# Second layer of a three-layer block: separate PSUM banks for exponentiated scores, normalised rows on ScalarE, a new order

## The chip, the cores and the metric

The kernel runs on one core of one Trainium2 chip. Times are device microseconds of that core, smaller is better.

## What is computed

`x` has 32 batches of 256 rows of 256 features, `ctx` 32 batches of 120 rows. Three residual layers follow one another; the change touches the second only. Cut to what matters:

```
x = x + tanh(g) * cross_attention_0(layernorm(x), ctx)                 # first layer
x = x + tanh(g) * recurrent_cell(layernorm(x))                         # its end is done in the second layer
# second layer, 16 heads of 16
q, k, v = layernorm(x) @ wq + bq, ctx @ wk + bk, ctx @ wv + bv
logits = q k^T / 4 + (mask - 1) * 1e9
out = (softmax(logits) * group_prob) @ v
x = x + tanh(g) * (out @ wo + bo)
# third layer: self-attention plus a mixture of experts
```

## The kernel before, in words

Each engine has its own program, an order written out by hand, and they meet through semaphores. A layer is a loop over steps, one batch per step, as a software pipeline: in a step, `m` is the batch whose attention starts, `l = m - 1` the one whose attention ends, `n = m + 1` the one whose queries, keys and values are made, `p = m + 2` the one whose rows are normalised. The layers are parted by a drain of all engines. Each engine's `second_layer` is its list for one step; a wait holds everything behind it on that engine.

Attention works on head pairs, 8 units a batch. In the second layer each unit is seen twice:
- `tops(u)`, u = 0 to 7: scores with queries on the partitions (a mask matmul and two of 240 columns), of which VectorE's `maximum(u)` (L1084) takes row maxima. From the first four comes the first `shift_half`, from the others the second: the negated maxima, transposed on TensorE, copied by ScalarE (`shift_half_turned`, L805) and moved by a DMA (`move_half`, L810) into four spare rows of `q_stack`.
- `second(u)`, called a pass here: the scores again with keys on the partitions, now with the shift (two matmuls of 256 columns, `stacked`, and a bf16 mask matmul of 512, `masked`), of which ScalarE's `exponential(u)` (L783) makes `probs`, and VectorE's `group(u)` (L1129) the product with `prob_k`. `products(u)` multiplies units u and u + 1 with the values into `o_ps`.

Before, `tops` and `second` share the two PSUM banks `score`, by u % 2. So a score waits for the exponential that last read its bank where the pass before it came from the other kind, and the other way round. The banks `dense` are used by the first and the third layer only. A step does units 4 to 7 of `l` and 0 to 3 of `m`; the end of a batch is: copies of `o_ps` (`attended_half`, att_t, L800), transposes (L1673), `attended` on VectorE (L1139, L1141), `turn_back` (L1449), the copy att_n (L815), the projection, `add_bias`, `add_rows` (y).

Queries and keys are split in a high part (ScalarE, `high`, L752) and a low one (VectorE, `queries_low`, `keys_low`, L1059). SyncE stores them to DRAM (L432: three q_d copies, three k_d copies) and, when all have landed, loads the stacks of the next step (q_stack L445, k_stack L448).

GpSimd finishes the first layer's recurrent cell for batch p: `before_tanh` (L547), `gated_previous` (L552), `after_tanh` (L560) give x2, whose statistics VectorE takes (`stats_of`, L1041 to L1047). GpSimd raises var + eps to -1/2 (`spread_root`, L624), VectorE makes (x - mean) * rstd (`normalised`, L1051), and TensorE transposes the rows at the start of the next step (`turn_rows`, L1449). GpSimd also issues the loads of hx and x_in (`load_x`, L503, L507), context (L514), masks, prob_k (L608) and residual (L616), in its list's order.

TensorE's order in a step before: turn_rows, tops 0 1, queries, tops 2 3, keys, passes 4 5, products 2, first shift, passes 6 7, tops 4, products 4, tops 5 6, products 6, tops 7, att_t tile 0, passes 0 1, att_t tile 1, values, second shift, pass 2, turn_back, pass 3, projection, products 0.

Of the kernel before, what the change touches and what calls it, by code (L numbers as in the profile page):

```python
# [11 lines left out]
ALU = mybir.AluOpType  # L12
# [67 lines left out]
def flamingo_block(nc, io, out, B):  # L80
    ctx = ExitStack()
    with ctx:
# [67 lines left out]
        rstd = sb("rstd", [P, QT])  # L150
        stats1 = sb("stats1", [P, QT, 6])
# [109 lines left out]
        xn_ready = signal("xn_ready", 1, 1, 1)  # L261
        mask_q_ready = signal("mask_q_ready", 1, 1, 0)
# [235 lines left out]
        def _(pool):  # L498
# [228 lines left out]
        def _(act):  # L727
# [43 lines left out]
            def exponential(L, m, u):  # L771
                at = probs[0:KQ[L], u % NPR, :]
                if L == 0:
                    act.wait_ge(clipped.sem, clipped.at(0, m, u + 1))
                    act.activation(at, at, ACT.Exp, scale=SCALE).then_inc(probs_ready.sem, 1)  # L775
                    return
                act.wait_ge(scores_made.sem, scores_made.at(L, m, u + 1))
                if u >= NPR:

                    act.wait_ge(pv_made.sem, pv_made.at(L, m, u - NPR + 1))  # L780
                else:
                    act.wait_ge(pv_made.sem, pv_made.at(L, m - 1, NU[L] + u - NPR + 1))
                act.activation(at, score[0:KQ[L], u % 2, :], ACT.Exp, scale=SCALE).then_inc(probs_ready.sem, 1)  # L783
# [73 lines left out]
            def second_layer(slot, m, n, l, r, p):  # L857
                if n is not None:
                    rows_turned(1, n)
                    high(1, n, q_made, qh_ready, qhl, 1, "bq", S)  # L860
                    high(1, n, k_made, kh_ready, khl, 0, "bk", S2)
                if l is not None:
                    exponential(1, l, 4)
                    exponential(1, l, 5)
                if m is not None:
                    shift_half_turned(1, m, 0)
                if l is not None:
                    exponential(1, l, 6)
                if m is not None:
                    move_half(1, slot, m, 0)  # L870
                if l is not None:
                    exponential(1, l, 7)
                if p is not None:
                    previous_tanh(p)
                if l is not None:
                    attended_half(1, l, 0)
                    attended_half(1, l, 1)
                if m is not None:
                    exponential(1, m, 0)
                    exponential(1, m, 1)  # L880
                    shift_half_turned(1, m, 1)
                if l is not None:
                    turned_back(1, l)
                if m is not None:
                    exponential(1, m, 2)
                    exponential(1, m, 3)
                    move_half(1, slot, m, 1)
# [99 lines left out]
        def _(dve):  # L987
# [182 lines left out]
            def normalised(L, p):  # L1170
                dve.wait_ge(rstd_ready.sem, rstd_ready.at(L, p))
                dve.wait_ge(xt_made.sem, xt_made.at(L, p - 1))
                normal(xn, x2 if L == 1 else x_in, mv, rstd).then_inc(xn_ready.sem, 1)
# [62 lines left out]
            def second_layer(slot, m, n, l, r, p):  # L1236
                if m is not None:
                    maximum(1, m, 0)
                    maximum(1, m, 1)
                    maximum(1, m, 2)  # L1240
                    maximum(1, m, 3)
                if n is not None:
                    queries_low(1, n)
                if m is not None:
                    shift_half(1, m, 0)
                if l is not None:
                    group(1 - slot, l, 4)
                    group(1 - slot, l, 5)
                if n is not None:
                    keys_low(1, n)  # L1250
                if l is not None:
                    group(1 - slot, l, 6)
                if m is not None:
                    maximum(1, m, 4)
                if l is not None:
                    group(1 - slot, l, 7)
                if m is not None:
                    maximum(1, m, 5)
                    maximum(1, m, 6)
# [7 lines left out]
                if p is not None:  # L1267
                    stats_of(1, p)
                if m is not None:
                    group(slot, m, 0)  # L1270
                    group(slot, m, 1)
                if p is not None:
                    normalised(1, p)
# [4 lines left out]
                if m is not None:  # L1278
                    group(slot, m, 2)
                if l is not None:  # L1280
                    add_rows(1, l)
                if m is not None:
                    group(slot, m, 3)
# [143 lines left out]
        def _(pe):  # L1427
# [113 lines left out]
            def tops(L, slot, m, u, l=None):  # L1541
# [6 lines left out]
                if u < 2 or u in (half, half + 1) and l is not None:  # L1548
# [44 lines left out]
            def stacked(L, slot, u):  # L1593

                kq = KQ[L]
                j, kt = unit(L, u)
                for par in range(2):
                    ins = mm(score[0:kq, u % 2, par * S:(par + 1) * S],
# [4 lines left out]
            def masked(slot, u):  # L1603
                return mm(score[0:S2, u % 2, :].rearrange("p (a q) -> p a q", a=2), identb[0:S2, 0:S2],
# [30 lines left out]
            def second(L, slot, m, u, before):  # L1635
# [7 lines left out]
                if i < 2 and before is not None:  # L1643
# [143 lines left out]
            def second_layer(slot, m, n, l, r, p):  # L1787
                if n is not None:
                    turn_rows(1, n)
                if m is not None:  # L1790
                    tops(1, slot, m, 0, l)
                    tops(1, slot, m, 1, l)
                if n is not None:
                    queries(1, n)
# [3 lines left out]
                if n is not None:  # L1798
                    keys(1, n)
                if l is not None:  # L1800
                    second(1, 1 - slot, l, 4, m)
                    second(1, 1 - slot, l, 5, m)
                    products(1, 1 - slot, l, 2)
                if m is not None:
                    shift_half(1, m, n, l, 0)
                if l is not None:
                    second(1, 1 - slot, l, 6, m)
                    second(1, 1 - slot, l, 7, m)
                if m is not None:
                    tops(1, slot, m, 4, l)  # L1810
                if l is not None:
                    products(1, 1 - slot, l, 4)
                if m is not None:
                    tops(1, slot, m, 5, l)
                    tops(1, slot, m, 6, l)
                if l is not None:
                    products(1, 1 - slot, l, 6)
# [4 lines left out]
                if m is not None:  # L1822
                    second(1, slot, m, 0, m)
                    second(1, slot, m, 1, m)
                if l is not None:
                    turn_attended_tile(1, l, m, 1)
                if n is not None:
                    vals(1, n)
                if m is not None:
                    shift_half(1, m, n, l, 1)  # L1830
                    second(1, slot, m, 2, m)
                if l is not None:
                    turn_back(1, l, m)
                if m is not None:
                    second(1, slot, m, 3, m)
# [3 lines left out]
                if m is not None:  # L1839
                    products(1, slot, m, 0)  # L1840
# [208 lines left out]
```

## Time and profile before

| | us |
|---|---|
| median of 3 runs | 2685.8 (2685.15 to 2692.43) |
| the profiled execution | 2692.68 |
| its span, first to last instruction | 2691.0 |
| first, second, third layer in the trace, about | 0 to 920, 920 to 1645, 1645 to 2691 |

Over the whole span TensorE's matmuls are busy 94%, VectorE 76%, ScalarE 49%, GpSimd 40%. The span's first and last instruction lie inside the execution that is timed, which is 1.7 us longer. PE is TensorE, PEld its weight loads, DVE VectorE, ACT ScalarE, POOL GpSimd, SP SyncE; a queue has a q behind its engine. A busy TensorE counts matmuls with modelled ends, so a full busy share does not say that the array streams at its peak.

### The profile page before, as it was taken

The page shows a single profiled execution, that of the slowest core. Times are in us where ns is not written, and L with a number is a line of the kernel's source. Part 1 is how long each engine was busy: PE and PEld are TensorE (multiplying, and loading weights), DVE is VectorE, ACT ScalarE, POOL GpSimd, SP SyncE. Part 2 cuts the span into 40 slices and gives each one's busy share as a digit, 9 for nine tenths or more (in the row PEclk, how much of TensorE's full clock was granted, in tenths as well). Part 3 has the DMA queues.
Part 4 walks back from the last instruction along what each step waited for, and adds up shares of the span by engine and source line. Part 5 has one row for each costly group of instructions (what it writes and reads, how often), then busy time and mean ns, then how long its engine had stood idle before and what let it go on. Part 6 is the DMA issues. An engine that isn't in the chain of part 4 may idle for free.

```text
span 2691.0 us, 62132 instructions
## 1 busy us (share of the span) xinstructions
PE 2520.9 (94%) x18696; PEld 1978.5 (74%) x18696; DVE 2057.7 (76%) x4792; ACT 1306.3 (49%) x2826; POOL 1074.7 (40%) x1173
## 2 busy tenths in 40 slices
PE   5999999999999489999999995999999999999998
PEld 3788888888887366666666663777777777777775
DVE  6788788888885188888888884777777777777775
ACT  2444444454444134444444442566566666566564
POOL 4354454554543456555555530222323222323222
PEclk7999999999999799999999997999999999999998
DMA  5655545555452267666666662444544444444441
GB/s 159 172 146 139 155 137 151 145 139 160 136 151 67 76 201 212 197 204 187 194 192 187 188 183 71 119 137 122 135 125 122 121 136 124 136 127 121 123 128 55
DMA packets 266444, 388.91 MB, mean 145 GB/s; under 512 B 76456, under 2 KB 226624, under 8 KB 254080
## 3 DMA queue, kind: packets, MB, share of 16 engines
q1 hardware_dynamic: 231952, 296.70, 38.9%
q0 software_dynamic: 28672, 86.28, 11.5%
q10 hardware_dynamic: 5744, 4.98, 0.6%
q8 instruction: 40, 0.66, 0.1%
q14 instruction: 36, 0.29, 0.0%
HBM read 218.51 MB, written 166.20 MB: 143 GB/s over the span
## 4 chain that ended last, share of the span: by engine, by line
PE 86%; issue 4%; DVE 4%; ACT 3%; POOL 2%; DMA 1%; SPq 0%; ACTq 0%; DVEq 0%; POOLq 0%
PE dense L1437 25%; PE score L1437 22%; PE work L1437 18%; PE o_ps L1437 11%; PE work L1449 3%; PE work L1673 2%; PE work L1585 2%; PE dense L1673 1%; DVE by_layer L1129 1%; DVE top L1084 1%; ACT probs L783 1%; ACT att_t L800 1%; ACT att_n L815 1%; ACT shift_t L805 1%; PE dense L1449 0%
## 5 line engine op out<-in xcount | busy, mean ns | idle before, releaser
L1084 DVE TENSOR_REDUCE top<-score 128x4 f32<-128x480 f32 (+1 forms) x1024 | 664.8, 671 | 249.6 <-PE score L1437 242.2
L783 ACT ACTIVATE probs<-score 128x512 f32<-128x512 f32 (+1 forms) x768 | 436.9, 596 | 285.2 <-PE score L1437 198.9
L1437 PE MATMUL dense<-parts_w,turned_parts 128*128 128x512 f32 (+1 forms) x1920 | 497.1, 379 | 0.0
L1437 PE MATMUL score<-k_stack,q_stack 96*128 96x240 f32 (+1 forms) x1536 | 481.6, 390 | 8.9 <-DMA k_stack<-k_d 4.8
L1437 PE MATMUL score<-q_stack,k_stack 100*120 100x256 f32 (+1 forms) x2048 | 443.4, 315 | 6.4 <-DVE top L1084 2.0
L1437 PEld LDWEIGHTS score<-q_stack,k_stack 100*120 100x120 f32 (+1 forms) x2048 | 330.0, 187 | 82.7 <-issue 30.7
L1437 PEld LDWEIGHTS dense<-parts_w,turned_parts 128*128 128x128 f32 x1920 | 317.1, 190 | 50.3 <-issue 13.2
L1437 PEld LDWEIGHTS score<-k_stack,q_stack 96*128 96x128 f32 x1536 | 293.8, 196 | 76.1 <-issue 29.2
L1437 PE MATMUL dense<-turned_parts,parts_w 128*128 128x256 f32 x2304 | 310.1, 287 | 7.7 <-POOL turned_parts L542 7.7
L1437 PEld LDWEIGHTS dense<-turned_parts,parts_w 128*128 128x128 f32 x2304 | 287.0, 191 | 8.5 <-POOL turned_parts L542 8.5
L624 POOL TENSOR_TENSOR rstd<-var_eps,neg_half 128x2 f32<-128x2 f32 x96 | 83.3, 867 | 360.7 <-DVE var_eps L1047 360.7
L1437 PE MATMUL o_ps<-probs,vx 128*32 128x256 f32 (+1 forms) x3072 | 218.0, 392 | 4.1 <-ACT probs L775 4.1
L1437 PE MATMUL score<-mask_q,identb 128*128 128x480 bf16 x512 | 194.2, 379 | 27.7 <-issue 13.5
L800 ACT ACTIVATE att_t<-o_ps 128x512 f32<-128x512 f32 x192 | 114.1, 595 | 190.6 <-PE o_ps L1437 166.6
L1115 DVE SCALAR_TENSOR_TENSOR probs<-score,mask_k 120x512 f32<-120x512 f32 x256 | 170.6, 688 | 42.0 <-PE score L1437 40.8
L1129 DVE TENSOR_TENSOR by_layer<-probs,prob_k 120x512 f32<-120x512 f32 x256 | 191.6, 770 | 13.7 <-ACT probs L783 12.5
L775 ACT ACTIVATE probs<-probs 120x512 f32<-120x512 f32 x256 | 156.6, 629 | 72.9 <-DVE probs L1115 68.7
L805 ACT ACTIVATE shift_t<-work 16x256 fp32r<-16x256 f32 x192 | 70.1, 365 | 205.8 <-PE work L1585 205.8
L752 ACT ACTIVATE qhl<-work,col_bq 128x256 fp32r<-128x256 f32 x192 | 80.6, 471 | 111.8 <-PE work L1437 110.3
L582 POOL TENSOR_TENSOR by_layer<-by_layer,y 128x512 f32<-128x512 f32 x32 | 55.3, 1728 | 199.2 <-ACT y L922 199.2
L1437 PE MATMUL work<-w_wo,att_n 128*128 128x256 f32 x512 | 126.2, 390 | 7.9 <-ACT att_n L815 7.9
L1437 PEld LDWEIGHTS o_ps<-probs,vx 128*32 128x32 f32 (+1 forms) x3072 | 73.9, 109 | 79.9 <-issue 24.8
(154 smaller groups left out, 4490.9 us busy)
## 6 DMA issues: line engine op xcount, KB each, us to landing
q_d<-qhl SPq DMA_DIRECT2D x288, 256.0 KB, 3.4
q_stack<-q_d SPq DMA_DIRECT2D x96, 768.0 KB, 5.7
k_d<-khl SPq DMA_DIRECT2D x96, 256.0 KB, 2.5
k_stack<-k_d SPq DMA_DIRECT2D x64, 384.0 KB, 7.9
k_d<-khl SPq DMA_DIRECT2D x192, 120.0 KB, 3.8
k_stack<-k_d SPq DMA_DIRECT2D x128, 180.0 KB, 6.0
x_d<-y SPq DMA_DIRECT2D x64, 256.0 KB, 2.2
x_in<-x_d POOLq DMA_DIRECT2D x64, 256.0 KB, 5.4
```

The source lines that it names most:

```text
L624: pool.tensor_tensor(rstd[:], var_eps[:], neg_half[:], ALU.pow).then_inc(rstd_ready.sem, 1)
L752: act.activation(part[:, 0, k, 0:N], work[:, bk, k * S:k * S + N], ACT.Identity, bias=col[f"{b}{L}"][:, k:k + 1]).then_inc(ready.sem, 1)
L775: act.activation(at, at, ACT.Exp, scale=SCALE).then_inc(probs_ready.sem, 1)
L783: act.activation(at, score[0:KQ[L], u % 2, :], ACT.Exp, scale=SCALE).then_inc(probs_ready.sem, 1)
L800: act.activation(att_t[:, 2 * g:2 * g + 2, :], o_ps[:, g, :], ACT.Copy).then_inc(att_t_ready.sem, 1)
L805: act.activation(shift_t[0:H, g, :], work[0:H, 1, 0:S], ACT.Copy).then_inc(shift_t_ready.sem, 1)
L1084: dve.tensor_reduce(top[:, t, heads * j:heads * (j + 1)], score[:, u % 2, 0:heads * keys].rearrange("p (h k) -> p h k", h=heads), AX.X, AL ...
L1115: dve.scalar_tensor_tensor(probs[0:S2, u % NPR, :].rearrange("p (a q) -> p a q", a=2), score[0:S2, u % 2, :].rearrange("p (a q) -> p a q", ...
L1129: dve.tensor_tensor(probs_g[0:S2, u % NPR, :].rearrange("p (a q) -> p a q", a=2), probs[0:S2, u % NPR, :].rearrange("p (a q) -> p a q", a= ...
L1437: return pe.matmul(dst, lhs, rhs, start=start, stop=stop, skip_group_check=True)
L1449: ins = pe.transpose(dst[:, k * S + t * P:k * S + (t + 1) * P], src[:, t, k * P:(k + 1) * P], ident[:])
L1673: ins = pe.transpose(dst[:, g * P:(g + 1) * P], att_t[:, g, t * P:(t + 1) * P], ident[:])
```

## The change

In the second layer:
- `second` writes the banks `dense` and `exponential` reads them; `tops` keeps `score`. Each kind waits for its own reader of two units before.
- `normalised(1, p)` moves from VectorE to the end of ScalarE's step, as x * rstd + shift_x. GpSimd makes shift_x = -mean * rstd with two more instructions around the power.
- `load_x` and `load_ctx` go ahead of `spread_root` on GpSimd; `load_group` and `load_residual` go ahead of `load_mask`.
- ScalarE, VectorE and TensorE get a new order in a step. TensorE's: pass 4, products 2, pass 5, tops 0 1, pass 6, turn_rows, tops 2 3, queries, tops 4, pass 7, tops 5, keys, tops 6, first shift, products 4 6, tops 7, att_t tile 0, values, pass 0, att_t tile 1, passes 1 2, second shift, pass 3, turn_back, products 0, projection. VectorE's: group 4, maximum 0 1, group 5, maximum 2 3, first shift, maximum 4, queries_low, groups 6 7, maximum 5, keys_low, maximum 6 7, attended tile 0, second shift, attended tile 1, groups 0 1, stats_of, groups 2 3, values, add_bias, add_rows.

The diff, cut to its core (the lists of TensorE and VectorE stand above):

```diff
             def spread_root(L, p):
                 pool.wait_ge(var_ready.sem, var_ready.at(L, p))
+                if L == 1:
+                    pool.sem_inc(passed, 1)
+                    pool.wait_ge(xn_ready.sem, xn_ready.at(1, p - 1))
+                    pool.sem_inc(passed, 1)
+                    pool.tensor_scalar(less[:], mv[:, :, 0], -1.0, None, ALU.mult).then_inc(root_made.sem, 1)
+                    pool.tensor_tensor(rstd[:], var_eps[:], neg_half[:], ALU.pow).then_inc(root_made.sem, 1)
+                    pool.wait_ge(root_made.sem, root_made.at(1, p))
+                    pool.tensor_tensor(shift_x[:], less[:], rstd[:], ALU.mult).then_inc(rstd_ready.sem, 1)
+                    return
                 pool.tensor_tensor(rstd[:], var_eps[:], neg_half[:], ALU.pow).then_inc(rstd_ready.sem, 1)
...
                 if p is not None:
                     after_tanh(p)
+                if ahead is not None:
+                    load_x(1, ahead)
+                if p is not None:
+                    load_ctx(1, p)
                     spread_root(1, p)
-                    load_ctx(1, p)
                 if n is not None:
                     keys_mask(1, 1 - slot, n)
+                    load_group(1 - slot, n)
+                if m is not None:
+                    load_residual(1, m)
                 if p is not None:
                     load_mask(1, p)
-                if m is not None:
-                    load_residual(1, m)
-                if ahead is not None:
-                    load_x(1, ahead)
-                if n is not None:
-                    load_group(1 - slot, n)
...
             def exponential(L, m, u):
+                banks = dense if L == 1 else score
...
-                act.activation(at, score[0:KQ[L], u % 2, :], ACT.Exp, scale=SCALE).then_inc(probs_ready.sem, 1)
+                act.activation(at, banks[0:KQ[L], u % 2, :], ACT.Exp, scale=SCALE).then_inc(probs_ready.sem, 1)
...
+            def normalised(p):
+                act.wait_ge(rstd_ready.sem, rstd_ready.at(1, p))
+                act.wait_ge(xt_made.sem, xt_made.at(1, p - 1))
+                for t in range(QT):
+                    ins = act.activation(xn[:, t, :], x2[:, t, :], ACT.Identity, bias=shift_x[:, t:t + 1],
+                                         scale=rstd[:, t:t + 1])
+                ins.then_inc(xn_ready.sem, 1)
...
             def second_layer(slot, m, n, l, r, p):
-                if n is not None:
-                    rows_turned(1, n)
-                    high(1, n, q_made, qh_ready, qhl, 1, "bq", S)
-                    high(1, n, k_made, kh_ready, khl, 0, "bk", S2)
                 if l is not None:
                     exponential(1, l, 4)
                     exponential(1, l, 5)
-                if m is not None:
-                    shift_half_turned(1, m, 0)
+                if n is not None:
+                    rows_turned(1, n)
                 if l is not None:
                     exponential(1, l, 6)
-                if m is not None:
-                    move_half(1, slot, m, 0)
-                if l is not None:
-                    exponential(1, l, 7)
+                if n is not None:
+                    high(1, n, q_made, qh_ready, qhl, 1, "bq", S)
                 if p is not None:
                     previous_tanh(p)
+                if l is not None:
+                    exponential(1, l, 7)
+                if n is not None:
+                    high(1, n, k_made, kh_ready, khl, 0, "bk", S2)
+                if m is not None:
+                    shift_half_turned(1, m, 0)
+                    move_half(1, slot, m, 0)
...
                     shift_half_turned(1, m, 1)
+                    move_half(1, slot, m, 1)
                 if l is not None:
                     turned_back(1, l)
                 if m is not None:
                     exponential(1, m, 2)
                     exponential(1, m, 3)
-                    move_half(1, slot, m, 1)
+                if p is not None:
+                    normalised(p)
...
                 half = NH[L]
-                if u < 2 or u in (half, half + 1) and l is not None:
+                if L == 1:
+                    pe.wait_ge(tops_read.sem, tops_read.at(1, m, u - 1) if u > 1 else tops_read.at(1, m - 1, NU[1] + u - 1))
+                elif u < 2 or u in (half, half + 1) and l is not None:
...
-                if i < 2 and before is not None:
+                if L == 1:
+                    pe.wait_ge(probs_ready.sem,
+                               probs_ready.at(1, m, u - 1) if u > 1 else probs_ready.at(1, m - 1, NU[1] + u - 1))
+                elif i < 2 and before is not None:
```

## Rows read from the trace of the kernel before

**Rows 1.** Windows: stretch, its length, busy us of PE, PEld, DVE, ACT, POOL, clock, DMA.
```profile
982.00:1588.00 606.00, 570.36 (x4488) 398.21 (x4484) 517.56 (x1127) 264.46 (x537) 327.41 (x371) 1.00 0.68 196
```

**Rows 2.** Timeline of PE: transposes of the normalised rows, first and last of that stretch.
```profile
982.45 0.66 PE L1449 MATMUL work<-ident,xn 128*128 128x128 f32 x4
...
1588.47 0.66 PE L1449 MATMUL work<-ident,xn 128*128 128x128 f32 x4
```

**Rows 3.** Waits, 1100 to 1521: who waited for whom, us in total, times, longest.
```profile
PEld score L1437 <- ACT probs L783: 12.6, 20, 0.7
...
PEld work L1437 <- ACT att_n L815: 11.3, 19, 0.6
...
PEld o_ps L1437 <- DVE by_layer L1129: 6.0, 11, 0.6
PE score L1437 <- ACT probs L783: 5.5, 20, 0.3
...
PE work L1437 <- ACT att_n L815: 4.4, 19, 0.2
PE o_ps L1437 <- DVE by_layer L1129: 4.3, 12, 0.4
```

**Rows 4.** Chain of waits, 1299.9 to 1343: start, us, what; x6 is two scores.
```profile
1299.95 0.65 PE work L1673 x4
...
1320.99 0.66 PE work L1673 x4
...
1329.92 0.87 PE score L1437 x6
```

**Rows 5.** Timeline of one step, PE: turn_rows, passes 4 and 5, then products 2.
```profile
1308.22 0.66 PE L1449 MATMUL work<-ident,xn 128*128 128x128 f32 x4
...
1313.10 0.47 PE L1437 MATMUL score<-q_stack,k_stack 100*120 100x256 f32 x2
...
1313.41 0.38 PE L1437 MATMUL score<-mask_k,identb 120*120 120x512 bf16 x1
...
1313.86 0.38 PE L1437 MATMUL score<-mask_k,identb 120*120 120x512 bf16 x1
...
1314.17 0.64 PE L1437 MATMUL o_ps<-by_layer,vx 120*32 120x256 f32 x8
```

**Rows 6.** Groups by line, 1100 to 1521: busy us, mean ns of one, idle before.
```profile
L624 POOL TENSOR_TENSOR rstd<-var_eps,neg_half 128x2 f32<-128x2 f32 x20 | 24.3, 1213 | 50.4 <-DVE var_eps L1047 50.4
L1051 DVE TENSOR_SCALAR xn<-xn,mv,rstd 128x256 f32<-128x256 f32 x38 | 23.9, 668 | 1.2
...
L752 ACT ACTIVATE qhl<-work,col_bq 128x256 fp32r<-128x256 f32 x38 | 16.0, 471 | 44.2 <-PE work L1437 44.2
...
L503 POOL DMA_DIRECT2D hx<-hx_d x19 | 13.8, 728 | 0.0
...
L590 POOL TENSOR_SCALAR mask_q<-mask_i 128x240 bf16<-128x240 int32 x20 | 7.8, 388 | 22.1 <-PE score L1437 22.1
```

**Rows 7.** Timeline around that step: a shift's move, keys_low, the issues of k_stack.
```profile
1305.11 0.64 ACTq L810 DMA_DIRECT2D q_stack<-shift_t  x1
...
1315.71 0.59 DVE L1059 SCALAR_TENSOR_TENSOR khl<-work,col_bk,khl 128x120 fp32r<-128x120 f32 x2
...
1320.36 0.87 SPq L448 DMA_DIRECT2D k_stack<-k_d  x2
```

**Rows 8.** DMA issues, 1100 to 1521: count, KB each, median us to landing.
```profile
k_stack<-k_d SPq DMA_DIRECT2D x40, 180.0 KB, 5.9
...
x_d<-xn SPq DMA_DIRECT2D x19, 256.0 KB, 2.4
```

**Rows 9.** DMA issues, 1315 to 1345, one store that met other transfers.
```profile
x_d<-xn SPq DMA_DIRECT2D x1, 256.0 KB, 5.3
```

**Rows 10.** Windows of one step: last two columns are DMA share and GB/s.
```profile
1310.00:1319.00 9.00, 8.77 (x76) 6.35 (x75) 7.53 (x17) 5.00 (x11) 4.80 (x6) 1.00 0.92 289
1321.00:1326.00 5.00, 4.78 (x30) 3.43 (x30) 4.50 (x15) 1.77 (x4) 2.49 (x3) 1.00 0.89 221
```

More of the change, by code:

```diff
@@ L1236, in second_layer @@
             def second_layer(slot, m, n, l, r, p):
+                if l is not None:
+                    group(1 - slot, l, 4)
                 if m is not None:
@@ L1239, in second_layer @@
                     maximum(1, m, 1)
+                if l is not None:
+                    group(1 - slot, l, 5)
+                if m is not None:
                     maximum(1, m, 2)
                     maximum(1, m, 3)
+                    shift_half(1, m, 0)
+                    maximum(1, m, 4)
                 if n is not None:
                     queries_low(1, n)
-                if m is not None:
[L1245 to L1250, printed above, removed]
                 if l is not None:
                     group(1 - slot, l, 6)
-                if m is not None:
-                    maximum(1, m, 4)
-                if l is not None:
                     group(1 - slot, l, 7)
@@ L1258, in second_layer @@
                     maximum(1, m, 5)
+                if n is not None:
+                    keys_low(1, n)
+                if m is not None:
                     maximum(1, m, 6)
@@ L1272, in second_layer @@
                 if p is not None:
-                    normalised(1, p)
+                    stats_of(1, p)
+                if m is not None:
+                    group(slot, m, 2)
+                    group(slot, m, 3)
                 if n is not None:
@@ L1596, in stacked @@
                 j, kt = unit(L, u)
+                banks = dense if L == 1 else score
                 for par in range(2):
-                    ins = mm(score[0:kq, u % 2, par * S:(par + 1) * S],
+                    ins = mm(banks[0:kq, u % 2, par * S:(par + 1) * S],
                              k_stack[0:SHIFTED, slot, par, j * KN[L] + kt * P:j * KN[L] + kt * P + kq], q_stack[0:SHIFTED, slot, j, :],
@@ L1787, in second_layer @@
             def second_layer(slot, m, n, l, r, p):
-                if n is not None:
-                    turn_rows(1, n)
+                if l is not None:
+                    second(1, 1 - slot, l, 4, m)
+                    products(1, 1 - slot, l, 2)
+                    second(1, 1 - slot, l, 5, m)
                 if m is not None:
@@ L1792, in second_layer @@
                     tops(1, slot, m, 1, l)
+                if l is not None:
+                    second(1, 1 - slot, l, 6, m)
                 if n is not None:
-                    queries(1, n)
+                    turn_rows(1, n)
                 if m is not None:
@@ L1798, in second_layer @@
                 if n is not None:
[L1799 to L1808, printed above, removed]
+                    queries(1, n)
                 if m is not None:
@@ L1811, in second_layer @@
                 if l is not None:
-                    products(1, 1 - slot, l, 4)
+                    second(1, 1 - slot, l, 7, m)
                 if m is not None:
                     tops(1, slot, m, 5, l)
+                if n is not None:
+                    keys(1, n)
+                if m is not None:
                     tops(1, slot, m, 6, l)
+                    shift_half(1, m, n, l, 0)
                 if l is not None:
+                    products(1, 1 - slot, l, 4)
                     products(1, 1 - slot, l, 6)
@@ L1829, in second_layer @@
                 if m is not None:
+                    second(1, slot, m, 0, m)
+                if l is not None:
+                    turn_attended_tile(1, l, m, 1)
+                if m is not None:
+                    second(1, slot, m, 1, m)
+                    second(1, slot, m, 2, m)
                     shift_half(1, m, n, l, 1)
-                    second(1, slot, m, 2, m)
+                    second(1, slot, m, 3, m)
                 if l is not None:
@@ L1834, in second_layer @@
                 if m is not None:
-                    second(1, slot, m, 3, m)
+                    products(1, slot, m, 0)
                 if l is not None:
```

29 lines of the change are left out of this document (9 added, 20 removed).

## The prediction, as it was put on record

> **What bounds the kernel now.** I read the windows first. In the steady part of the second layer the granted clock is 1.00, the higher of TensorE's two levels (2.4 GHz), and TensorE is busy 570.36 of 606 us; VectorE is busy 517.56, ScalarE 264.46, GpSimd 327.41 [rows 1]. That stretch holds 28 steps, one batch each, counted by the transposes of the normalised rows that open them: 606.0 us between the first and the last of them [rows 2], so 21.64 us a step. TensorE bounds the layer, but not as tightly as its busy share says: 35.6 us of the stretch (1.27 us a step) are idle, and since a matmul's end is modelled, the weight loads show better where the head of its stream really stood. The reader is to see in the waits that three causes stand out, all of them another engine's result: the exponential that frees a score bank (5.5 us by the matmuls, 12.6 by the weight loads, over 20 steps), the copy att_n (4.4 and 11.3 over 19), and the product with prob_k (4.3 and 6.0) [rows 3]. The cleanest step, from one transpose of att_t to the next one a step later, takes 21.04 us [rows 4], so about 0.6 us of a mean step is scatter on top.
>
> **The change, part by part.** All sums are per step; about 30 steps count (28 between the two rows, and most of two more at the ends).
>
> 1. *Exponentiated scores in the two dense banks.* Today tops(4) needs the bank that pass 6 wrote, and waits for its exponential. With banks of its own, a maximum's score waits for the maximum two before it, and a pass waits for the exponential two before it, each with several matmul groups between. The wait [rows 3] goes: 0.28 us by the matmuls, 0.63 by the weight loads. The matmul's figure takes the drain of the last matmul as work, the load's counts time in which the array still worked, so they are the two ends; I take the middle, 0.45.
> 2. *products(0) between turn_back and the projection.* The copy att_n then runs beside the 16 matmuls of products(0). The wait goes: 4.4/20 = 0.22 to 11.3/20 = 0.57, middle 0.40. If VectorE brings groups 0 and 1 late, that cover is gone and the wait stands at products(0) instead. The two other waits of this stretch stay: the last copy of att_t is still covered by one score only, and the second shift copy by one pass only.
> 3. *Normalised rows off VectorE.* Two instructions of 0.668 us [rows 6] leave VectorE, 1.34 of its 517.56/28 = 18.5 us; it is not the bound, so alone this is worth nothing, but the groups that TensorE waits for come earlier: of 0.22 to 0.30 us [rows 3] I take 0.20 as gone. On ScalarE two activations come in; nearest row, the biased 128x256 one, 0.471 us [rows 6], so 0.94, on an engine with half its time idle. They stand last in its step, ahead of the next exponentials, which is a new wait: behind it queue exp(4) and exp(5) of the next step, and for those the group products and passes six and seven.
> 4. *GpSimd.* Beside the power (1.213 us) come two multiplications of 128x2. Their price isn't in the trace: the nearest rows are the mask (0.388 us, a far larger tile, so an upper end unless the fixed part decides) and the power itself on the same shape [rows 6]. So 2.0 to 3.6 us with the power. I take 2.0: the power is the odd one among GpSimd's operations, and a plain multiplication is nearer to the mask. Between the statistics' end and the transposes that need the rows lie products(0), the projection, and of the next step products(2), three passes and two scores; the last five alone take 3 x 0.62 + 0.87 = 2.7 us [rows 4, 5], so 2.0 + 0.94 fits under the whole. Cost nothing, as long as that holds.
> 5. *Loads moved on GpSimd's queue.* The loads of hx and x_in, last but one before, now go out right after after_tanh, ahead of the root, and so do the context's. Each issue holds GpSimd 0.73 us [rows 6]; taking the context's as the same (estimate), the root starts 2.2 us later only where it was not waiting for the statistics, and in the steady part it waits for them anyway. In the first step of the layer nothing hides it: 1.5 us once, an estimate from those issues, less the wait that they overlap. before_tanh, which waited for these loads, then has them early. The residual, mask and prob_k loads go later, each with most of a step of slack.
> 6. *The new order of passes and scores.* Adjacent passes fill each other's start. A pair takes 1.07 us (1313.10 to 1314.17); a lone one would be 0.31 to its mask matmul and 0.31 from that to the next group, 0.62 [rows 5]. Three pairs become one: two broken ones cost 0 to 2 x 0.17 = 0.34. I take 0.25, nearer the upper end, since the 0.31s are measured. The second shift's move now goes out ahead of the copy att_n on ScalarE: 0.64 us of issue [rows 7], under pass 3 and turn_back, so nothing; it must land before pass 4, behind products(0) and the projection. SyncE's list stays, but y, which it waits for, comes after groups 2 and 3; behind it stand x2's store and the next step's q_d stores, wanted only when queries is done, past the step's first third: nothing.
>
> Sum: -0.45 - 0.40 - 0.20 + 0.25 = -0.80, a step of 20.84 us. The busy time of TensorE itself, 570.36/28 = 20.37 [rows 1], lies below that, so there is room for it.
>
> **The loop that must also fit.** A batch's queries and keys leave through DRAM and come back as the stacks, for the next step's tops(0). Today keys_low ends 8.1 us after turn_rows began (1308.22 to 1315.71 + 0.59), the last k_stack load goes out at about 1320.9, 4.6 us later, and lands 5.9 us after that [rows 5, 7, 8]: 10.5 from keys_low, at 1326.8, 3.1 us before tops(0) begins at 1329.92 [rows 4]. The new order starts turn_rows after tops(0), tops(1) and pass six, 0.87 for two scores and 0.62, so 1.5 us behind tops(0) [rows 4, 5], and has about as much work between it and keys_low (estimate: 8.1 stays). So 1.5 + 8.1 + 10.5 = 20.1 us: just under 20.84, where it had slack. What moves it: the q_d and k_d stores no longer meet the loads of hx, x_in, the residual and prob_k, which fill the transfer engines to 0.92 of their time for 9 us; but the stack loads, which had the engines to themselves (0.89 for 5 us) [rows 10], now start within 1 us of hx and x_in. Those two are 512 KB; at the 289 GB/s of the full stretch [rows 10] that is 1.8 us. The ends are 20.1 - 1.0 (k_d's landing under light load, an estimate) and 20.1 + 1.8 = 21.9. I take 20.5 for the loop, the middle, so TensorE's 20.84 decides.
>
> **Total.** 30 x -0.80 + 1.5 = -22.5 us. The profiled execution took 2692.68 (span 2691.0, 1.7 around it), 6.9 above the median of the three runs; the difference carried to the median gives 2685.8 - 22.5 = 2663.3.
>
> **The rivals.**
> - *More goes than the middle* (0.17). All of the idle matmul time, 1.27 us a step, or the weight loads' waits in full, 0.63 + 0.57 + 0.30 = 1.5. For it: the scatter of 0.6 us may fall with the waits; against: two waits stay and the pairs are broken. 30 x 1.27 to 1.5, with the 1.5 of the fill: 2649 to 2642; I price it 2646.
> - *Another wait takes the place* (0.16). The normalised rows on ScalarE hold back exp(4): with both multiplications at the power's price, GpSimd takes 3.6 us instead of 2.0, exp(4) comes 1.6 us later, and some half of that shows at group 4 and the maximum behind it, 0.8 a step. That undoes the sum: 2686. The same would come of a pass waiting for the exponential two before it. For it: every engine's list is in order, so one late result stops the list. Against: ScalarE is busy 44% of the time.
> - *Slower: the stack loads collide with hx and x_in* (0.17). Place: the stretch from after_tanh to tops(0). Price: a store of 256 KB that met other loads took 5.3 us to land where its median is 2.4 [rows 8, 9], 2.9 more. Then the loop is 20.1 + 2.9 = 23.0, 1.36 over today's step, 30 x 1.36 = +41: 2727. It decides from 21.64 - 20.1 = 1.5 us of added landing on; at the bandwidth's 1.8 us it is a mere +8 to +10 (2695). For it: both groups of transfers now start together. Against: the first has 1 us lead and the stores ahead are lighter.
>
> The Trainium skill (DMA: Bandwidth & Descriptors, "Issuing engines are not separate DMA queues") says that transfers started by different engines run on the same 16 DMA engines and interleave; by it, hx and x_in on GpSimd's queue don't run beside the stack loads for free. The longer landing under load [rows 9] agrees.
>
> - *The change doesn't do what it says*: the second layer alone writes the dense banks as scores, and the others leave them between layer ends, so I give this nothing of its own.
>
> **How the numbers follow.** Forecast 0.50, more 0.17, no change 0.16, slower 0.17. The range goes from 2642, the deepest bound, to 2695, the bandwidth bound of the loop; it leaves out the full collision and some of the tails. The forecast's own range is 2652 to 2676 (20.5 to 21.25 us a step). A measurement of this kernel tells about 0.3% (8 us) from no change. Faster: 0.50 + 0.17 = 0.67; same: 0.16 and a little of the collision's mild end, less what scatters out, 0.16; slower 0.17.
>
> **What would show it.** In the profile after: steps of about 20.8 us between transposes of normalised rows; no wait of score matmuls for the exponential, none of the projection for att_n; VectorE about 17 us a step; stacks landing less than 1 us before tops(0). If TensorE waits there for k_stack, the loop rules and the collision is the cause; if exp(4) starts late behind the normalised rows, the second rival. Wrong altogether would be waits that vanish as named while the step stays at 21.6, or a step below 20.3.

## The result, and the profile after

The changed kernel takes 2812.68 us (median of 4 runs, 2802.0 to 2813.73) against 2689.11 of the kernel before (median of 4): a ratio of 1.0442, with a 95% interval of 1.0409 to 1.0476. (The two medians by themselves divide to 1.0460, which lies inside.) The forecast was 2663.3 and the range ended at 2695: the sign was wrong, and the size lies outside.

The windows show where it went. This is a steady stretch of the second layer after the change, with the columns of [rows 1].

```profile
1104.00:1595.00 491.00, 421.60 (x3037) 294.66 (x3036) 332.95 (x722) 200.77 (x400) 216.43 (x286) 0.90 0.57 161
```

TensorE is busy 86% of it, where it was 94%, and the granted clock is 0.90 where it was 1.00. The transposes of xn stand once in each step; the timeline of TensorE has them at these two places, 19 steps apart:

```profile
1104.06 0.60 PE L1469 MATMUL work<-ident,xn 128*128 128x128 f32 x4
...
1595.86 0.60 PE L1469 MATMUL work<-ident,xn 128*128 128x128 f32 x4
```

That is 25.88 us a step, against 21.64 [rows 2]: 4.24 more, and some 30 such steps are 127 us, about the whole loss. The waits of TensorE over the same stretch, all of its matmuls' and three of its weight loads':

```profile
PE dense L1457 <- DMA q_stack<-shift_t: 64.1, 19, 5.4
PE work L1699 <- ACT att_t L821: 3.5, 19, 0.2
...
PEld work L1457 <- ACT att_n L836: 7.8, 19, 0.4
...
PEld dense L1457 <- ACT probs L796: 4.1, 25, 0.4
...
PEld o_ps L1457 <- DVE by_layer L1153: 3.7, 17, 0.2
```

By the matmuls the waits for the exponential, for att_n and for the group products [rows 3] are all gone, as forecast. By the weight loads, the other end that the prediction used, the exponential's has fallen most, from 12.6 to 4.1 us; att_n's stands at 7.8/19 = 0.41 us a step (11.3/19 = 0.59 before), and the group products' at 3.7 (6.0 before). In place of the matmuls' waits stands one that the kernel before didn't have: pass 4, now the first work of a step, waits 64.1/19 = 3.37 us for the move of the second shift into `q_stack`. The chain of waits shows it within one step:

```profile
1323.45 0.96 PE dense L1457 x6
1324.41 0.33 PE work L1607 x2
...
1324.85 0.38 ACT shift_t L826
1325.23 0.02 issue
1325.25 7.15 DMA q_stack<-shift_t
1332.40 0.04 issue
1332.44 1.03 PE dense L1457 x3
1333.47 1.87 PE o_ps L1457 x16
1335.33 1.01 PE dense L1457 x3
1336.35 0.88 PE score L1457 x6
1337.22 0.46 PE dense L1457 x3
```

The chain doesn't pass through turn_back, products(0) and the projection: they ran beside the transfer. ScalarE issues the move at 1325.25, and it lands 7.15 us later, for 16 KB. What else was under way is in the DMA view of three narrow windows of that step, 1323 to 1327, 1328 to 1330.5 and 1330.5 to 1331.5 (queue 1 is SyncE's, 0 GpSimd's, 10 ScalarE's; packets, MB, share of the 16 engines):

```profile
q1 hardware_dynamic: 148, 0.91, 88.7%
...
q0 software_dynamic: 173, 0.57, 86.6%
q1 hardware_dynamic: 41, 0.09, 16.7%
...
q0 software_dynamic: 66, 0.15, 50.6%
q10 hardware_dynamic: 20, 0.02, 7.6%
```

First the stack loads alone, then GpSimd's loads with the rest of the stacks, and only at the end, beside GpSimd's last packets, the 20 packets of the move, 5.3 us or more after its issue. The transfers landed in the order in which they were issued, whichever queue they came from: hx went out at 1323.41 and landed at about 1330.6, x_in 1324.19 and 1331.7, the context 1324.91 and 1332.2, the move 1325.25 and 1332.4. In the kernel before, the engines were idle when the move went out at 1305.11 [rows 7], and its 20 packets had moved by 1307.0; the DMA view from 1306.2 to 1307 has them:

```profile
q10 hardware_dynamic: 20, 0.02, 6.9%
```

The windows by the microsecond (columns as above, the last one from the next step) show the second part of the price:

```profile
1328.00:1329.00 1.00, 0.92 (x5) 0.46 (x3) 0.82 (x3) 0.47 (x1) 0.91 (x3) 1.00 1.04 224
1329.00:1330.00 1.00, 0.00 (x0) 0.00 (x0) 0.75 (x2) 0.62 (x2) 0.63 (x1) 1.00 0.96 254
...
1331.00:1332.00 1.00, 0.00 (x0) 0.00 (x0) 0.00 (x0) 0.00 (x0) 0.46 (x1) 1.00 0.44 131
1332.00:1333.00 1.00, 0.56 (x3) 0.41 (x3) 0.00 (x0) 0.00 (x0) 1.00 (x3) 0.84 1.02 331
1333.00:1334.00 1.00, 1.00 (x10) 0.38 (x12) 0.00 (x0) 0.50 (x1) 0.98 (x2) 0.50 0.94 221
...
1335.00:1336.00 1.00, 1.00 (x7) 0.73 (x4) 0.41 (x1) 0.00 (x0) 0.00 (x0) 0.50 0.35 119
1336.00:1337.00 1.00, 1.00 (x8) 0.76 (x6) 0.19 (x1) 0.60 (x1) 0.00 (x0) 0.96 0.00 0
...
1362.00:1363.00 1.00, 1.00 (x6) 0.86 (x5) 0.50 (x1) 0.36 (x1) 0.00 (x0) 0.50 0.00 0
```

TensorE idles from 1328.9 to 1332.4; shortly after it starts again the granted clock is 0.50, the lower of its two levels, for some 3 us. In the next step, where TensorE starts again at 1357.4, it is low for some 7 us. Over the 19 steps of the stretch it is low for about 3 us in eight and about 7 us in eleven, which fits the mean of 0.90: (1 - 0.90)/0.5 x 25.88 = 5.2 us a step. In the chain, products(2) takes 1.87 us there, and 1.00 in e1's, where the clock is 1.00. So each step pays for the wait and then for slow work.

The Trainium skill (DMA: Bandwidth & Descriptors, "Queues, rings and completion order") says that each DMA engine takes turns between the queues that have work, a packet at a time; by that, the move's few packets would come through early. In this trace none of them moved in the first 5.3 us and they landed behind all that was issued before them, and the measurement decides.

### The profile page after: what moved, and what is told of

It reads as the page before. It is cut to its first block, busy times and chain, and to the rows that moved or that the text cites. A ratio compares the mean times of both kernels' runs of the same rounds, so it can differ in the third digit from the quotient of the medians.

```text
span 2810.8 us, 62269 instructions
## 1 busy us (share of the span) xinstructions
PE 2566.3 (91%) x18696; PEld 2012.4 (72%) x18696; DVE 2038.6 (73%) x4728; ACT 1346.2 (48%) x2890; POOL 1078.0 (38%) x1237
## 3 DMA queue, kind: packets, MB, share of 16 engines
q0 software_dynamic: 28672, 86.28, 11.3%
## 4 chain that ended last, share of the span: by engine, by line
PE 83%; DMA 10%; issue 2%; ACT 2%; DVE 2%; POOL 1%; SPq 0%; ACTq 0%; DVEq 0%; POOLq 0%
PE dense L1457 29%; PE score L1457 20%; PE work L1457 16%; PE o_ps L1457 11%; DMA q_stack<-shift_t 8%; PE work L1469 2%; PE work L1699 2%; PE work L1607 2%; PE dense L1699 1%; DMA k_stack<-k_d 1%; ACT shift_t L826 1%; ACT att_t L821 1%; PE dense L1469 0%; DVE top L1108 0%; DMA row_bv<-in_bv 0%
## 5 line engine op out<-in xcount | busy, mean ns | idle before, releaser
L1457 PE MATMUL score<-k_stack,q_stack 96*128 96x240 f32 (+1 forms) x1536 | 499.6, 401 | 9.5 <-DMA k_stack<-k_d 5.5
L796 ACT ACTIVATE probs<-score 128x512 f32<-128x512 f32 x512 | 294.6, 595 | 225.9 <-PE score L1457 148.8
L1457 PE MATMUL score<-q_stack,k_stack 100*128 100x256 f32 (+1 forms) x1536 | 321.6, 305 | 5.8 <-DMA q_stack<-shift_t 1.8
L1457 PEld LDWEIGHTS score<-q_stack,k_stack 100*128 100x128 f32 (+1 forms) x1536 | 247.2, 188 | 74.0 <-issue 28.0
L1153 DVE TENSOR_TENSOR by_layer<-probs,prob_k 120x512 f32<-120x512 f32 x256 | 209.1, 846 | 121.8 <-ACT probs L796 121.7
L796 ACT ACTIVATE probs<-dense 120x512 f32<-120x512 f32 x256 | 148.9, 596 | 255.3 <-PE dense L1457 255.2
L1457 PE MATMUL dense<-q_stack,k_stack 100*120 100x256 f32 x512 | 141.1, 363 | 101.2 <-DMA q_stack<-shift_t 101.0
L1457 PEld LDWEIGHTS dense<-q_stack,k_stack 100*120 100x120 f32 x512 | 90.3, 215 | 150.7 <-DMA q_stack<-shift_t 72.8
L636 POOL TENSOR_TENSOR rstd<-var_eps,neg_half 128x2 f32<-128x2 f32 x64 | 45.9, 717 | 276.6 <-DVE var_eps L1071 276.6
L555 POOL TENSOR_SCALAR hx<-hx,tg 128x512 f32<-128x512 f32 x32 | 50.4, 1574 | 248.5 <-ACT hx L816 248.5
```

The source lines that it names most:

```text
L555: pool.tensor_scalar(hx_in[:], hx_in[:], tg[:, 2:3], None, ALU.mult).then_inc(gated_h.sem, 1)
L796: act.activation(at, banks[0:KQ[L], u % 2, :], ACT.Exp, scale=SCALE).then_inc(probs_ready.sem, 1)
L1153: dve.tensor_tensor(probs_g[0:S2, u % NPR, :].rearrange("p (a q) -> p a q", a=2), probs[0:S2, u % NPR, :].rearrange("p (a q) -> p a q", a= ...
L1457: return pe.matmul(dst, lhs, rhs, start=start, stop=stop, skip_group_check=True)
```

## The experiments

All are set against the kernel before, on the same chip. The wait is that of pass 4 for the move, from the same table as above.

| run | ratio (95% interval) | median us | wait, us a step |
|---|---|---|---|
| the changed kernel | 1.0442 (1.0409 to 1.0476) | 2812.68 | 3.37 |
| e1: loads behind the root | 1.0001 (0.9989 to 1.0013) | 2690.42 | 0.83 |
| e2: separate banks alone | 0.9987 (0.9977 to 0.9997) | 2687.31 | none |
| e3: changed, TensorE kept busy | 1.0291 (1.0274 to 1.0309) | 2769.05 | filled |
| e4: GpSimd's new list alone | 1.0008 (0.9997 to 1.0018) | 2694.09 | none |
| e5: e1 and products(2) ahead of pass 4 | 0.9889 (0.9872 to 0.9905) | 2663.91 | twice in all |
| e6: e2 and e4 | 0.9939 (0.9922 to 0.9955) | 2676.0 | none |
| e7: hx alone ahead of the root | 1.016 (1.0143 to 1.0177) | 2737.03 | 1.87 |
| e8: normalised rows on ScalarE alone | 1.0035 (1.0025 to 1.0044) | 2702.45 | none |
| e9: e5, rows back on VectorE | 0.9942 (0.9921 to 0.9963) | 2675.6 | twice in all |
| e10: changed, products(2) ahead of pass 4 | 1.0256 (1.0238 to 1.0273) | 2761.19 | 2.15 |

My theory after the result (A) was that the loads of hx, x_in and context, moved ahead of the root, stand in front of the move, and that pass 4 now wants the move too soon. Its rivals: the stack loads alone hold it (B), or another part of the change costs the time (C).

**e1: the loads behind the root.**

```diff
+                if p is not None:
+                    spread_root(1, p)
                 if ahead is not None:
                     load_x(1, ahead)
                 if p is not None:
                     load_ctx(1, p)
-                    spread_root(1, p)
```

> The changed kernel, with the loads of hx, x_in and context behind the root on GpSimd instead of ahead of it. Theory A (transfers are served in the order of issue over all queues, and the second shift's move stands behind these three loads, 632 KB, about 2.5 us of full engines, as well as behind the stack loads): the move lands some 2.5 us earlier, pass 4 waits about 1 us instead of 3.5, the clock does not fall, and a step takes 20.8 to 21.8 us: 2650 to 2690 us. Theory B (the stack loads alone hold the move, the three loads change little): pass 4 still waits 3 us or more, a step stays over 25 us, 2790 to 2815 us. Theory C (another part of the change costs the time): the wait for the move shrinks but the time stays within 1% of 2812.

The wait of TensorE for the move, from the chain one such transfer, and the windows:

```profile
PE dense L1458 <- DMA q_stack<-shift_t: 19.8, 24, 2.7
```

```profile
1334.96 4.20 DMA q_stack<-shift_t
```

```profile
1104.00:1595.00 491.00, 464.64 (x3723) 333.73 (x3721) 410.12 (x882) 245.70 (x490) 266.99 (x353) 1.00 0.68 197
```

The move lands after 4.20 us instead of 7.15, the wait falls to 0.83 us, and the clock over the same stretch is 1.00 again. A swap of two groups of instructions on GpSimd takes back the whole 4.4%. B, which left pass 4 a wait of 3 us or more, is wrong as stated; a weak form of it holds for what is left: with the stack loads alone in front, the move still comes 0.8 us late. C falls. The time lies just above the upper edge of what A expected, and e1 is no faster than the kernel before. Its later steps are shorter, 21.06 us on the mean between 1109.4 and 1593.7, but its first two take 46.0 us where the kernel before takes 36.1.

**e7: one load of three in front.** `load_x` is split, so that hx goes ahead of the root, x_in and the context behind it:

```diff
                 if ahead is not None:
-                    load_x(1, ahead)
-                if p is not None:
-                    load_ctx(1, p)
-                    spread_root(1, p)
+                    load_x(1, ahead, 0)
+                if p is not None:
+                    spread_root(1, p)
+                if ahead is not None:
+                    load_x(1, ahead, 1)
+                if p is not None:
+                    load_ctx(1, p)
```

> The changed kernel with hx alone ahead of the root, x_in and context behind it: 256 of the 632 KB stay in front of the move. Theory A (served in the order of issue, by bytes): the move lands about 1.0 us later than in e1, pass 4 waits 1.6 to 2.0 us; a step of 22.1 us with the clock held, 2710 to 2730 us, up to 2 us a step more (2785) if that wait is already enough for the clock to fall. If the queues are served in turns and one load more or less does not matter: as e1, 2680 to 2695 us.

```profile
PE dense L1462 <- DMA q_stack<-shift_t: 37.4, 20, 3.2
```

With 0, 256 and 632 KB in front (e1, e7, the changed kernel) the wait is 0.83, 1.87 and 3.37 us: 1.04 for the first 256 KB and 1.50 for the other 376, both 4.0 us per 1000 KB, about what the engines moved in the stretches at full share. So it goes by bytes ahead in the order of issue. What was varied stands on GpSimd's queue only; that SyncE's stack loads count in the same way rests on the traces. The granted clock over the stretch 1104 to 1595 is 0.95: it falls after some of the waits.

**e3: TensorE kept busy through the wait.** Ahead of pass 4's wait for the move, 16 mask matmuls into the bank that pass 4 overwrites; they wait for that bank's last reader, and their results are thrown away.

```diff
+                if L == 1 and u == NH[1]:
+                    pe.wait_ge(probs_ready.sem, probs_ready.at(1, m, u - 1))
+                    for _ in range(16):
+                        masked(slot, u, start=True)
                 if i == 0:
                     pe.wait_ge(shift_moved.sem, shift_moved.at(L, m, 16 * (g + 1)))
```

> The changed kernel with 16 extra mask matmuls (3.4 us at the full clock) ahead of the wait of pass 4 for the move, into the bank that pass 4 overwrites; work added, none removed. If the clock's fall after the wait costs time of its own (the trace shows it at 0.50 for about 3 us of each step), the step gets 1.0 to 1.6 us shorter although more is done: 2765 to 2785 us. If what follows is bound by something else, or the extra matmuls only add to the wait: 2810 us or more.

```profile
1104.00:1595.00 491.00, 482.89 (x3649) 343.45 (x3649) 368.86 (x794) 219.47 (x438) 235.42 (x312) 1.00 0.62 175
```

TensorE's clock stays at 1.00, and the kernel gets 2812.68 - 2769.05 = 43.6 us shorter by doing more (by the two ratios 1.5%, some 41 us). The move still lands 7.17 us after its issue in e3's chain, so the wait is as long as it was, only filled. Over 30 steps that is 1.5 us a step, as expected, the price of the slow clock by itself. In the steady stretch it is more: a step takes 23.79 us (1100.53 to 1599.95, 21 steps) instead of 25.88, 2.1 less. The other 2.9% above the kernel before is mainly the wait.

**e10: products(2) first, loads as in the change.**

```diff
-                    second(1, 1 - slot, l, 4, m)
                     products(1, 1 - slot, l, 2)
+                    second(1, 1 - slot, l, 4, m)
                     second(1, 1 - slot, l, 5, m)
```

> The changed kernel, loads ahead of the root as in the change, with products(2) ahead of pass 4 alone. Theory A (the loads in front of the move are the larger part, the place of pass 4 the smaller): the wait falls by products(2), from 3.5 to about 2.5 us a step, the clock still falls in many steps: 2740 to 2785 us. If the place of pass 4 alone was the fault: 2660 to 2690 us, as e5.

```profile
PE dense L1457 <- DMA q_stack<-shift_t: 42.9, 20, 4.2
```

One microsecond of other work ahead of pass 4 takes 1.2 us off the wait; 2.15 stay (and in 6 steps a wait of the scores for the maxima comes in, 8.6 us in all). The place of pass 4 alone was not the fault.

**e5: both mended.** e1 with the swap of e10.

> As e1_loads_behind_root, and on TensorE products(2) goes ahead of pass 4, so that its 1.0 us lies under the move's way. Theory A (what is left of the gain after e1 is the wait for the move behind the stack loads, 19.8 us over 24 steps, 0.8 a step): the wait goes, steps of 20.3 to 20.6 us, 2660 to 2675 us, 0.6 to 1.1% faster than the kernel before. If products(2) then waits for group 3, or tops(0) for the stacks that land 0.6 us after the projection: within 8 us of e1, 2680 to 2695 us.

The windows, the waits of TensorE over the same stretch, and the timeline of TensorE ten steps apart:

```profile
1104.00:1561.00 457.00, 447.63 (x3616) 325.77 (x3613) 387.41 (x856) 236.19 (x477) 256.79 (x342) 1.00 0.71 206
```

```profile
PE work L1700 <- ACT att_t L822: 4.2, 23, 0.2
PE score L1458 <- DVE top L1109: 1.4, 3, 0.8
PE dense L1458 <- DMA q_stack<-shift_t: 1.3, 2, 1.1
```

```profile
1309.92 0.60 PE L1470 MATMUL work<-ident,xn 128*128 128x128 f32 x4
...
1510.44 0.60 PE L1470 MATMUL work<-ident,xn 128*128 128x128 f32 x4
```

A step takes 20.05 us, below the 20.84 that I forecast for the change, with TensorE busy 98%. The kernel is 1.1% faster than before (interval 0.95% to 1.28%), so this version beats both. It doesn't give 30 x 1.6 us, since the first eleven steps stay at 20 to 24 us, 242.4 in all against 233.7 before; why they do is open.

**e2, e4, e6, e8, e9: the parts.** e2 is the kernel before with the banks and their waits; e4 has GpSimd's new list in the old order; e6 both; e8 the normalised rows on ScalarE with GpSimd's two multiplications, in the old order.

> The kernel before with the exponentiated scores in the dense banks and their waits, nothing else. As the prediction costed it, the wait of tops(4) for the exponential goes: 0.28 to 0.63 us a step, 30 steps, 8 to 19 us faster than the kernel before: 2667 to 2678 us. If the wait only moves to the next cause in the lists (att_t, the group products): within 4 us of the kernel before. If the banks themselves are what costs the time in the changed kernel: slower, towards 2800.

```profile
PE o_ps L1438 <- DVE by_layer L1130: 5.3, 14, 0.4
PE score L1438 <- DVE top L1085: 4.7, 11, 0.6
PE work L1438 <- ACT att_n L816: 4.6, 20, 0.2
```

The wait for the exponential, 5.5 us before [rows 3], is gone from the table, and a wait for the maxima, 4.7 us, has come in. The banks alone are worth 0.13%: in the old order the next cause stood right behind.

> The kernel before with GpSimd's new list alone (hx, x_in and context ahead of the root, prob_k and residual ahead of the masks). Theory A says that these loads hurt only where a move wanted soon stands behind them: here pass 4 comes 8 us after the second shift's move, and nothing else waits, so within 10 us of the kernel before, 2675 to 2695 us. If the early loads cost time by themselves (their contention with the stacks, or GpSimd's queue): 2720 us or more.

The loads in front are harmless (0.08%, not told from zero) where nobody waits soon for what stands behind them. In the old order pass 4 comes 8 us after the move.

> The kernel before with the separate banks and GpSimd's new list, its old order and its old normalised rows. By the parts alone: the steps of e4 (21.05 and 21.39 in turn) less the bank's 0 to 0.3: 2670 to 2690 us. If the early loads were what hurts: 2720 us or more.

0.61% faster, more than the parts' sum, and in the lower half of what I expected. The tables of waits by the matmuls show how the parts help each other. In e2 the waits for the group products and the maxima stand where the exponential's was; in e4 the group products' is gone and the exponential's still there; in e6 all three are gone. A step of e6 takes 20.77 us (1100.31 to 1577.94, 23 steps), one of e4 21.21 (1102.48 to 1590.27): 0.44 less, the 0.45 of point 1. How GpSimd's list takes away the group products' wait isn't shown.

> The kernel before with the normalised rows on ScalarE (end of its step) and GpSimd's two multiplications, nothing else. The prediction costed it at nothing but a little of the wait for group products: 2678 to 2692 us. If the rows come too late for the transposes that open the next step in the old order: 0.5 to 1 us a step more, 2705 to 2720 us.

```profile
1349.56 1.27 POOL L550 TENSOR_TENSOR hx<-hx,cu 128x512 f32<-128x512 f32 x1 [5.42 <-DMA x_in<-x_d]
1350.86 0.63 ACT L815 ACTIVATE hx<-hx 128x512 f32<-128x512 f32 x1 [3.98 <-POOL hx L550]
...
1352.52 0.66 PE L1693 MATMUL work<-ident,att_t 128*128 128x128 f32 x4 [2.33 <-ACT att_t L820]
```

0.35% slower, between the two cases. In this timeline of a long step the loads of hx and x_in, late in the old list, come later still; ScalarE's tanh waits 3.98 us for them and holds the copy of att_t behind it, and TensorE waits 2.33 us. So this part costs a little in the old order.

**e9: e5 with the rows back on VectorE,** behind groups 2 and 3, and GpSimd's single power.

> As e5_products_before_pass4, with the normalised rows back on VectorE (behind groups 2 and 3) and GpSimd's one power alone. In e5 VectorE is busy 387 of 457 us, so 17.0 of a 20.0 us step; two instructions of 0.67 us make it 18.3. If the rows' move to ScalarE carries part of e5's gain (the end of VectorE's list is late for the next step's maxima and groups): 10 to 25 us more than e5, 2674 to 2690 us. If it carries none, as the old order's alone did: within 6 us of e5, 2658 to 2670 us.

```profile
1104.00:1561.00 457.00, 447.20 (x3610) 325.05 (x3609) 399.72 (x905) 210.65 (x428) 236.69 (x296) 1.00 0.71 204
```

The median is 11.7 us above e5's, as the first case had it; whether for the reason given there isn't shown. In the steady stretch TensorE is busy 447.20 us as against 447.63 in e5: the rows' engine makes no difference there. The difference lies in the layer's first eleven steps, 253.0 us against 242.4. So about half of e5's gain, 0.6% of 1.1%, needs neither the activations nor the offset.

## Why the prediction was wrong, point by point

**The step that failed** is the end of point 6: that the second shift's move "must land before pass 4, behind products(0) and the projection" and so costs nothing. The lead was read from TensorE's list and the landing was never priced. The lead is 1328.9 - 1325.25 = 3.65 us, and the landing took 7.15. In the kernel before, pass 4 came 8.0 us after the move (1305.11 to 1313.10 [rows 5, 7]), and the transfer engines were idle when the move went out. The new order shortened the lead, and put the move right behind the stack loads; point 5 then put 632 KB more in between, and asked of those loads only what they wait for and who waits for them, not whose transfer they precede. e1 and e10 show that the loads are the larger part of it, e5 that with both mended the forecast's size is reached.

**The collision rival** had the place (after_tanh to the next step's start), the transfers and the direction, at a chance of 0.17, but looked at the stacks. They landed in time: TensorE's table after has no wait for k_stack, and the loop through DRAM, which I put just under the step, doesn't bind at 20.05 us in e5 either. The victim was a transfer of 16 KB in the same stretch. The rival also lacked the second price, the clock: 43.6 us by e3.

**What held.** By the matmuls, the waits for the exponential, att_n and the group products went (points 1 to 3). By the weight loads point 2's did not: att_n's fell from 0.59 to 0.41 us a step, in e5 too (9.1/22), so it gave about 0.2 where the sum has 0.40. Point 1 alone was mis-sized in the old order: 0.13%, where 0.45 us a step would be 0.5%, because another wait took the place; with that wait away, from e4 to e6, its size is right. Point 3, that the rows' engine alone is worth nothing, holds in the steady stretch (e9), less so in the first steps (e9) and in the old order (e8).

**Sizes that were off in the sum.** Point 6's +0.25 for broken pairs wasn't there: in the chain above a lone pass takes 0.46 us, where the prediction took 0.62, and a pair 0.96. The -0.80 a step was too small: a step of e5 is 1.59 us shorter than before, about the "more goes" rival's 1.5, and below the 20.3 that the prediction named as a sign of being wrong altogether. The floor that it gave, TensorE's own busy time of 20.37 us a step, was none: in e5 that is 447.63/457 x 20.05 = 19.64. So 0.73 of the 1.59 came out of the busy time and 0.86 out of the idle time; what shortened the busy time beyond the passes isn't shown. That e5's median of 2663.91 meets the forecast is luck: its steps are shorter and its first steps slower than I allowed for.

**The start of the layer.** The first two steps, 36.1 us before (923.68 to 959.74), take 50.8 us in the changed kernel (923.86 to 974.66). Point 5's 1.5 us for the loads is not what was too low: e4, with these loads early in the old order, takes 37.7, and e1, with the loads behind the root in the new order, 46.0. Most of it came with the new order, for which the prediction had no such term.

**GpSimd's and ScalarE's prices** (point 4), from the groups by line of the changed kernel, 1104 to 1595:

```profile
L810 ACT ACTIVATE xn<-xn,shift_x,rstd 128x256 f32<-128x256 f32 x38 | 20.7, 593 | 20.0 <-POOL shift_x L634 20.0
L632 POOL TENSOR_TENSOR rstd<-var_eps,neg_half 128x2 f32<-128x2 f32 x19 | 16.0, 843 | 0.0
L634 POOL TENSOR_TENSOR shift_x<-less,rstd 128x2 f32<-128x2 f32 x19 | 9.2, 485 | 1.5
L631 POOL TENSOR_SCALAR less<-mv 128x2 f32<-128x2 f32 x19 | 5.0, 262 | 22.5 <-DVE var_eps L1071 22.4
```

The three operations take 0.262 + 0.843 + 0.485 = 1.59 us, under the 2.0 taken; the activations 0.593 each where the nearest row said 0.471 [rows 6].

## What to carry to other kernels

When work moves within a hand-written order, list every transfer that lands in that stretch, the small ones above all, and ask of each: what was issued before it on any queue, how many bytes, and when is it wanted. A load that nobody waits for can still cost time if a wanted one stands behind it. Where a wait of some 3 us leaves TensorE idle, look at the granted clock after it: the slow work that follows can cost about half as much again as the wait.

## What the runs showed of the hardware that was not expected

- A 16 KB transfer issued behind 1.1 MB of stack loads and 632 KB of other loads landed 7.15 us later, behind all of them, though nothing else stood on its queue; with the 632 KB out of the way 4.20 us. With the engines idle its packets had moved within 1.9 us.
- With TensorE idle for some 3.4 us in each step the granted clock went to 0.50 each time, for about 3 us in eight of 19 steps and about 7 us in eleven; with waits of 0.83 us on the mean and 2.7 at most (e1) it stayed at 1.00. Filling the idle time with useless matmuls made the kernel 43.6 us faster.
- On GpSimd, for 128x2, a multiplication by a constant took 0.262 us, one of two tensors 0.485 and the power 0.843 (1.213 in the kernel before [rows 6]).
